# Attention's queries, keys and scores laid on 128 partitions instead of 96

## The chip, the cores and the metric

One core of one Trainium2 chip runs the kernel. The metric is the device time of one launch in microseconds; the times shown are those of whole executions, and beside them stands one execution that the hardware profiler recorded. TensorE does matrix products (a weight load and a matmul for each pass; a float32 product takes two such pairs), VectorE and ScalarE work on rows of partitions, GpSimd does a few small steps and indirect transfers.

## What is computed

One vision-transformer block on 32 images of 16 patches each: 512 tokens, 192 features, all in float32. Patches are embedded, a small state-space layer follows, then causal attention, then a mixture of 8 experts. What the change touches is the attention:

```python
def _attention(x, qkv_w, qkv_b, proj_w, proj_b):
    B, T, C = x.shape                       # 32 images, 16 tokens, 192 features
    H, D = (N_HEAD, C // N_HEAD)            # 12 heads of 16
    qkv = x @ qkv_w + qkv_b
    q, k, v = jnp.split(qkv, 3, axis=-1)
    ...
    scores = jnp.einsum('bhqd,bhkd->bhqk', q, k) / math.sqrt(D)
    causal = jnp.tril(jnp.ones((T, T), bool))
    scores = jnp.where(causal, scores, NEG_INF)
    attn = jax.nn.softmax(scores, axis=-1)
    y = jnp.einsum('bhqk,bhkd->bhqd', attn, v)
    y = y.transpose(0, 2, 1, 3).reshape(B, T, C)
    return y @ proj_w + proj_b
```

The reference then passes the normalised sum of this and its input to the router and the experts.

## The kernel before

The kernel is written engine by engine: each engine has a list of instructions that it works through in order, and semaphores tie the lists together. So the order around the change is written out by hand, and an instruction that waits holds up all that stands behind it in its engine's list.

Tokens come in four tiles of 128 (`NT`), in two groups `u` of two tiles each, which are 16 images or 256 tokens (`UN`). The 192 features are split in two halves of 96 (`HALF`), since a matmul contracts over at most 128 partitions. Heads go in pairs: a pair is 32 features, so 96 features are three pairs and 128 are four.

The attention runs in these steps:

- `layer_norm(1, ...)` on VectorE (L920 to L973) normalises the tokens; `transpose_normalised(1, u)` (L555 to L564) turns each group on TensorE, one transpose for each token tile and feature half. ScalarE (L479) and VectorE (L958) copy the two halves to `xT` with the norm's weight and bias.
- `query_or_key(kind, c, u)` (L655, its matmuls L659) computes queries (kind 0) or keys (kind 1) for feature half `c` and token group `u`. The first half is done for all tokens ahead of the scores, the second in between them. ScalarE (L485, L488) and VectorE (L1022, L1025) add the biases; the queries are written twice, masked to the one and the other head of a pair (`qx`).
- `values(t)` (L664, matmuls L667) computes the values of a token tile; VectorE adds their bias (`copy_values`, L1030).
- `scores(c, b)` (L671, matmuls L676) computes the scores of image `b`, half `c`: three matmuls of 32 rows by 32 columns over 16 keys, each on its own tile of the array and its own output partitions. Both halves of a group's 16 images land in one bank, 96 partitions by 512 columns; `s_acc` is raised after the second half. A mask matmul (L689) opens each bank. Queries and keys of the second half stand after images 1, 8, 15 and 22 of the first loop, values after 3, 11 and 19 of the second, and a filler (`keep_warm`, L553: a bfloat16 matmul of zeros over 512 columns whose result nobody reads) after images 0, 22, 25, 26 and 27.
- `shift(u)` (L1033) takes the greatest score off each row, ScalarE takes Exp (L506, L510), `normalise(u)` (L1042) divides by the sum. All three work on 96 by 512.
- `transpose_probabilities(u)` (L710, L716) turns the probabilities, ScalarE spreads them over both heads of a pair (`spread_probabilities`, L495), `attend(u)` (L720, L734) applies them to the values, `outputs_of_even_heads` (L502) and `outputs_of_odd_heads` (L1053) collect the result, and `project_attention(u)` (L745) projects it.

Lists around the change. VectorE: `copy_values(0)`, `shift(0)`, `copy_values(1)`, `normalise(0)`, `shift(1)`, `normalise(1)`, `outputs_of_odd_heads(0)`. ScalarE: Exp of group 0, `spread_probabilities` of tiles 0 and 1, Exp of group 1, `outputs_of_even_heads(0)`. TensorE behind the scores: 2 fillers, `transpose_probabilities(0)`, 6 fillers, `attend(0)`, 3 fillers, `transpose_probabilities(1)`, `project_attention(0)`, 1 filler, `attend(1)`.

Of the kernel before, what the change touches and what calls it, by code (L numbers as in the profile page):

```python
# [12 lines left out]
AX_X = mybir.AxisListType.X  # L13
# [19 lines left out]
PAIRS = HALF // PAIR  # L33
U = 2
# [68 lines left out]
WARM_AFTER_IMAGE = (0, 22, 25, 26, 27)  # L103


T_BANK = (((4, 5), (2, 3)), ((1, 2), (7, 0)), ((1, 2), (5, 6)))
# [21 lines left out]
def constants():  # L128
# [6 lines left out]
    c[:HALF, C_CM:C_CM + T] = np.where(np.arange(T)[None, :] <= (p[:HALF] % T)[:, None], 0.0, NEG)  # L135
# [12 lines left out]
def vit_block(nc, patches, tok_w, w_in, w_z, w_state, w_out, qkv_w, proj_w, gate_w, fc_w, pj_w,  # L148
              pp, qp, sp_par, rows, pj_b, consts, empty, out):
    ctx = ExitStack()  # L150
    with ctx:
# [15 lines left out]
        qpt = sb("qpt", [HALF, QP_W])  # L167
# [9 lines left out]
        qkvw = sb("qkvw", [HALF, 2, 3 * D])  # L177
# [16 lines left out]
        xT_one = sb("xT", [HALF + 1, 2, N])  # L194
        xT = xT_one[0:HALF, :, :]
# [7 lines left out]
        qbm = sb("qbm", [HALF, 2])  # L203
        kT = sb("kT", [HALF, 2, N])
# [4 lines left out]
        qx = flat_hid[0:HALF, 0:4 * N].rearrange("p (c b a q) -> p c b a q", c=2, b=B, a=2)  # L209
        px = flat_hid[:, 4 * N:4 * N + NT * HEADS * 2 * T].rearrange("p (t h a q) -> p t h a q", t=NT, h=HEADS, a=2)  # L210
        v = sb("v", [P, NT, D])
        top_score = sb("top_score", [HALF, 2 * UB])
        total = sb("total", [HALF, U, 2 * UB])
        prob = xc[0:HALF, 0:U, :]
# [51 lines left out]
        hmask = cst[0:HALF, C_HM:C_HM + 2]  # L266
# [153 lines left out]
        def _(act):  # L420
# [56 lines left out]
            for u in range(U):  # L477
                act.wait_ge(ln_T, 4 + 2 * u + 1)
                nc.scalar.activation(xT[:, 0, u * UN:(u + 1) * UN], bank[T_BANK[1][u][0]][0:HALF, 0:UN], ACT.Identity,  # L479
                                     scale=qpt[:, QP_L1W:QP_L1W + 1],  # L480
                                     bias=qpt[:, QP_L1B:QP_L1B + 1]).then_inc(xT_act, 1)
            act.wait_ge(qk_acc, 1)
            act.wait_ge(small_ready, 2)
            for a in range(2):
                nc.scalar.activation(qx[:, 0, :, a, :], bank[3][0:HALF, :].rearrange("p (b q) -> p b q", b=B),  # L485
                                     ACT.Identity, scale=hmask[:, a:a + 1], bias=qbm[:, a:a + 1]).then_inc(qx_act, 1)
            act.wait_ge(qk_acc, 4)
            nc.scalar.activation(kT[:, 1, :], bank[6][0:HALF, :], ACT.Identity,  # L488
# [28 lines left out]
            for u in range(U):  # L517
                act.wait_ge(ln_T, 8 + 2 * u + 1)
                nc.scalar.activation(xT[:, 0, u * UN:(u + 1) * UN], bank[T_BANK[2][u][0]][0:HALF, 0:UN], ACT.Identity,
                                     scale=qpt[:, QP_L2W:QP_L2W + 1],  # L520
                                     bias=qpt[:, QP_L2B:QP_L2B + 1]).then_inc(xT_act, 1)
# [23 lines left out]
        def _(pe):  # L545
# [9 lines left out]
            def transpose_normalised(n, u):  # L555

                for c in range(2):
                    for i in range(UT):
                        t = u * UT + i
                        if c == 0:  # L560
                            pe.wait_ge(ln_ready, n * NT + t + 1)
                        ins = nc.tensor.transpose(bank[T_BANK[n][u][c]][0:HALF, i * P:(i + 1) * P],
# [92 lines left out]
            def query_or_key(kind, c, u):  # L655

                at, n = kind * D + c * HALF, slice(u * UN, (u + 1) * UN)
                for k in range(2):
                    ins = mm(bank[3 + 2 * kind + c][0:HALF, n], qkvw[:, k, at:at + HALF], xT[:, k, n],  # L659
                             start=(k == 0), stop=(k == 1))  # L660
                if u == U - 1:
                    ins.then_inc(qk_acc, 1)

            def values(t):  # L664

                for k in range(2):
                    ins = mm(bank[(7, 0)[t // 2]][:, (t % 2) * D:(t % 2 + 1) * D], xT[:, k, t * P:(t + 1) * P],  # L667
                             qkvw[:, k, 2 * D:3 * D], start=(k == 0), stop=(k == 1))
                ins.then_inc(v_acc, 1)

            def scores(c, b):  # L671

                u, at = b // UB, c * UN + b % UB * T
                for i in range(PAIRS):
                    r = slice(i * PAIR, (i + 1) * PAIR)
                    ins = mm(bank[1 + u][r, at:at + T], qx[r, c, b, :, :].rearrange("p h q -> p (h q)"),  # L676
                             kT[r, c, b * T:(b + 1) * T], start=False, stop=(c == 1 and b % UB == UB - 1),
                             skip_group_check=True, tile_position=(i * PAIR, i * PAIR))
                if c == 1 and b % UB == UB - 1:
                    ins.then_inc(s_acc, 1)  # L680

            for kind in range(2):
                for u in range(U):
                    if kind == 0:
                        input_ready(1, u)
                    query_or_key(kind, 0, u)
            pe.wait_ge(cstb_ready, 1)
            for u in range(U):
                mm(bank[1 + u][0:HALF, :], cstb[0:HALF, C_ID:C_ID + HALF],  # L689
                   cstb[0:HALF, C_CM:C_CM + T].unsqueeze(1).to_broadcast([HALF, B, T]), start=True, stop=False,  # L690
                   skip_group_check=True)
            values(0)

            wide = {1: (0, 1, 0), 8: (0, 1, 1), 15: (1, 1, 0), 22: (1, 1, 1)}
            pe.wait_ge(qx_act, 2)
            pe.wait_ge(kT_dve, 1)
            for b in range(B):
                scores(0, b)
                if b in wide:
                    query_or_key(*wide[b])  # L700
            pe.wait_ge(qx_dve, 2)
            pe.wait_ge(kT_act, 1)
            for b in range(B):
                scores(1, b)
                if b in (3, 11, 19):
                    values((3, 11, 19).index(b) + 1)
                if b in WARM_AFTER_IMAGE:
                    keep_warm(bank[3], 1)

            def transpose_probabilities(u):  # L710

                pe.wait_ge(prob_ready, u + 1)
                for t in range(u * UT, (u + 1) * UT):
                    for c in range(2):
                        at = c * UN + t % UT * P
                        ins = nc.tensor.transpose(bank[PT_BANK[t]][:, c * HALF:(c + 1) * HALF], prob[:, u, at:at + P],  # L716
                                                  ident[0:HALF, 0:HALF])
                    ins.then_inc(p_T, 1)
# [191 lines left out]
        def _(dve):  # L910
# [9 lines left out]
            def layer_norm(n, src, added, summed=None, copied=None, affine=None, between=None):  # L920
# [31 lines left out]
                def transposed(u):  # L952
                    dve.wait_ge(ln_T, 2 * (U * n + u) + 2)
                    to, at = xT[:, 1, u * UN:(u + 1) * UN], bank[T_BANK[n][u][1]][0:HALF, 0:UN]
                    if affine is None:
                        V.tensor_copy(to, at).then_inc(xT_dve, 1)  # L956
                    else:
                        V.tensor_scalar(to, at, qpt[:, affine[0] + 1:affine[0] + 2], qpt[:, affine[1] + 1:affine[1] + 2],  # L958
# [62 lines left out]
            dve.wait_ge(qk_acc, 2)  # L1021
            V.tensor_scalar(kT[:, 0, :], bank[5][0:HALF, :], qpt[:, QP_KB:QP_KB + 1], None, ALU.add).then_inc(kT_dve, 1)  # L1022
            dve.wait_ge(qk_acc, 3)
            for a in range(2):
# [276 lines left out]
```

## Time and profile before

| | us |
|---|---|
| median of 3 runs | 138.09 |
| lowest, highest | 138.06, 143.71 |
| the profiled execution | 137.84 |
| its span, first to last instruction | 136.0 |

| engine | busy, us | share of the span |
|---|---|---|
| TensorE, matmuls | 126.0 | 93% |
| TensorE, weight loads | 96.8 | 71% |
| VectorE | 62.6 | 46% |
| ScalarE | 39.6 | 29% |
| GpSimd | 26.0 | 19% |

The weight loads overlap the matmuls. Matmuls are pipelined: one starts long before the one ahead of it has ended, so what a stretch costs is read from start to start. Times within the execution are microseconds from the span's start. The attention described above lies between about 35 and 70.

### The profile page before, as it was taken

How to read it: one execution, taken by the hardware profiler on the slowest of the kernel's cores; microseconds unless marked ns; L12 is line 12 of the kernel's file. 1: busy time of each engine (PE TensorE's matmuls, PEld its weight loads, DVE VectorE, ACT ScalarE, POOL GpSimd, SP SyncE). 2: the span in 40 equal slices, each digit the busy share in tenths (PEclk: the TensorE clock that was granted, in tenths of full speed). 3: DMA queues.
4: the chain of work that ended last, by engine and by line, in shares of the span. 5: the costliest groups of instructions: out<-in, count | busy, mean ns of one | idle time of the engine just before them, and what ended most of it. 6: DMA issues, size and time to landing. Idle time of an engine off the chain costs nothing.

```text
span 136.0 us, 3373 instructions
## 1 busy us (share of the span) xinstructions
PE 126.0 (93%) x1429; PEld 96.8 (71%) x1429; DVE 62.6 (46%) x201; ACT 39.6 (29%) x98; POOL 26.0 (19%) x31
## 2 busy tenths in 40 slices
PE   6999599989999999998898799999999999999991
PEld 2799187455477667555464399888998888899880
DVE  2005847927812416867576872401460154261562
ACT  0041114771440051342622400261405501615000
POOL 0000400000895000000220077700007152020000
PEclk9999999999999999999999999999999999999999
DMA  4999989999500000000348999919301011003503
GB/s 98 357 297 353 234 310 412 411 467 400 195 0 5 5 2 5 5 5 0 137 149 268 414 422 388 396 57 180 104 0 57 30 36 58 0 0 116 150 0 116
DMA packets 11776, 22.57 MB, mean 166 GB/s; under 512 B 3057, under 2 KB 7842, under 8 KB 11730
## 3 DMA queue, kind: packets, MB, share of 16 engines
q1 hardware_dynamic: 9344, 19.25, 40.1%
q10 hardware_dynamic: 1698, 1.36, 3.5%
q0 software_dynamic: 720, 1.75, 3.5%
q8 instruction: 11, 0.18, 0.5%
q14 instruction: 3, 0.02, 0.1%
HBM read 19.43 MB, written 4.26 MB: 174 GB/s over the span
## 4 chain that ended last, share of the span: by engine, by line
PE 75%; DVE 16%; issue 2%; ACT 2%; POOL 2%; DVEq 0%; POOLq 0%; ACTq 0%
PE bank L847 12%; PE bank L827 10%; PE bank L553 8%; PE bank L832 6%; PE bank L659 6%; PE bank L794 5%; DVE conv L1000 4%; PE bank L576 4%; PE bank L676 4%; PE bank L852 3%; PE bank L667 2%; PE bank L858 2%; PE bank L745 2%; PE bank L597 2%; PE bank L734 2%
## 5 line engine op out<-in xcount | busy, mean ns | idle before, releaser
L540 ACT ACTIVATE hid<-bank,ppt 128x160 f32<-128x160 f32 x48 | 14.5, 401 | 33.4 <-PE bank L832 33.4
L553 PE MATMUL bank<-zeros 128*128 128x512 bf16 x77 | 22.1, 407 | 1.2 <-DVE zeros L975 1.2
L847 PE MATMUL bank<-pjw,hid 128*128 128x192 f32 x96 | 17.2, 330 | 0.0
L847 PEld LDWEIGHTS bank<-pjw,hid 128*128 128x128 f32 x96 | 15.4, 190 | 0.7 <-issue 0.7
L380 POOL TENSOR_TENSOR rstd<-ve,cst 128x2 f32<-128x2 f32 x6 | 4.3, 725 | 59.3 <-DVE ve L942 40.9
L1172 DVE TENSOR_TENSOR conv<-bank,pjb 128x192 f32<-128x192 f32 x10 | 3.6, 357 | 25.1 <-PE bank L847 23.2
L553 PEld LDWEIGHTS bank<-zeros 128*128 128x128 bf16 x77 | 7.2, 101 | 8.3 <-issue 1.9
L415 POOL DMA_INDIRECT choice_out<-conv,put x7 | 6.7, 958 | 26.8 <-DVE put L1152 13.6
L407 POOL DMA_INDIRECT slot_rows<-tokw,to_row x8 | 8.0, 997 | 9.7 <-DVE to_row L1119 7.6
L827 PE MATMUL bank<-ssm,fcw 128*128 128x160 f32 x60 | 9.2, 303 | 0.0
L827 PEld LDWEIGHTS bank<-ssm,fcw 128*128 128x128 f32 x60 | 8.4, 190 | 0.3 <-issue 0.3
L659 PE MATMUL bank<-xT,qkvw 96*96 96x256 f32 x32 | 8.1, 390 | 0.0
L676 PEld LDWEIGHTS bank<-kT,hid 32*32 32x32 f32 x384 | 5.2, 107 | 3.7 <-issue 3.7
L794 PE MATMUL bank<-ssm,tokw 128*128 128x160 f32 x48 | 6.8, 301 | 0.6 <-DVE ssm L1107 0.6
L794 PEld LDWEIGHTS bank<-ssm,tokw 128*128 128x128 f32 x48 | 6.5, 190 | 1.1 <-DVE ssm L1107 1.1
L676 PE MATMUL bank<-kT,hid 32*32 32x16 f32 x384 | 6.6, 180 | 0.2 <-ACT kT L488 0.2
L1000 DVE SCALAR_TENSOR_TENSOR conv<-bank,ppt,conv 128x480 f32<-128x480 f32 (+2 forms) x9 | 6.0, 681 | 1.2 <-ACT conv L447 1.0
L576 PEld LDWEIGHTS bank<-tokw,pat 128*128 128x128 f32 x32 | 5.9, 213 | 0.7 <-DMA pat<-in_patches 0.7
L576 PE MATMUL bank<-tokw,pat 128*128 128x192 f32 x32 | 6.2, 358 | 0.0
L982 DVE TENSOR_TENSOR h<-bank,row 128x192 f32<-128x192 f32 x4 | 1.4, 347 | 9.8 <-PE bank L581 9.8
L659 PEld LDWEIGHTS bank<-xT,qkvw 96*96 96x96 f32 x32 | 4.8, 162 | 1.5 <-issue 0.2
L597 PE MATMUL bank<-xT,win 96*128 96x256 f32 (+1 forms) x24 | 5.6, 382 | 0.2 <-DVE xT L956 0.2
(141 smaller groups left out, 186.4 us busy)
## 6 DMA issues: line engine op xcount, KB each, us to landing
fcw<-in_fc_w SPq DMA_DIRECT2D x8, 768.0 KB, 9.0
pjw<-in_pj_w SPq DMA_DIRECT2D x8, 576.0 KB, 10.9
pat<-in_patches SPq DMA_DIRECT2D x6, 256.0 KB, 4.5
slot_rows<-in_empty SPq DMA_DIRECT2D x1, 1300.0 KB, 16.2
pat<-slot_rows SPq DMA_DIRECT2D x7, 130.0 KB, 2.6
choice_out<-zeros SPq DMA_DIRECT2D x1, 768.0 KB, 17.5
pjb<-in_pj_b SPq DMA_DIRECT2D x1, 768.0 KB, 3.6
pat<-choice_out SPq DMA_DIRECT2D x4, 192.0 KB, 3.9
```

Source lines behind the costliest of these rows:

```text
L407: nc.gpsimd.indirect_dma_start(out=slot_rows, out_offset=bass.IndirectOffsetOnAxis(ap=to_row[:, j:j + 1], axis=0), in_=xs[:, t, :], in_off ...
L540: nc.scalar.activation(hid[:, e % HB, f, :], bank[2 * (e % 2) + m][:, n * CAP:(n + 1) * CAP], ACT.Gelu, bias=ppt[:, PP_FCB + e * KF + f:PP ...
L553: mm(to[:], zeros_b[:, 0:P], zeros_b[:], start=True, stop=True)
L576: mm(bank[t][:, 0:D], pat[:, i, t * P:(t + 1) * P], tokw[:, i, :], start=(i == 0), stop=False)
L597: ins = mm(bank[(6 + m) % 8][:, n], win[r, c, m * P:(m + 1) * P], xT_one[r, c, n], start=(c == 0), stop=(c == 1))
L659: ins = mm(bank[3 + 2 * kind + c][0:HALF, n], qkvw[:, k, at:at + HALF], xT[:, k, n], start=(k == 0), stop=(k == 1))
L676: ins = mm(bank[1 + u][r, at:at + T], qx[r, c, b, :, :].rearrange("p h q -> p (h q)"), kT[r, c, b * T:(b + 1) * T], start=False, stop=(c = ...
L794: ins = mm(bank[INTO[e]][:, c * CAP:(c + 1) * CAP], xs[:, t, c * P:(c + 1) * P], oh[:, e, t, :], start=(t == 0), stop=(t == NT - 1))
L827: mm(to(f), fcw[:, e, 0, f * P:(f + 1) * P], xbT[e][:, 0, :], start=(f % (KF // 2) == 0), stop=False, skip_group_check=True)
L832: ins = mm(to(f), fcw[r, e, 1, f * P:(f + 1) * P], xbT[e][r, 1, :], start=False, stop=(n == KF // 2 - 1), skip_group_check=True, tile_posi ...
L847: ins = mm(to[:, 0:D], hid[:, first_e % HB, f, 0:P], pjw[:, first_e, f, :], start=(f == 0), stop=(f == KF - 1))
L1000: ins = V.scalar_tensor_tensor(sv[:, :, s:T], xv[:, :, 0:T - s], ppt[:, tap + TAPS - 1 - s:tap + TAPS - s], sv[:, :, s:T], ALU.mult, ALU.add)
```

## The change

Queries, keys and scores are laid out over 128 partitions. The features are split 128 + 64 instead of 96 + 96, for these steps only.

- The transposes of this norm give 128 features in the first part. The remaining 64 are produced by plain matmuls with the identity, twice, onto partitions 0 to 63 and 64 to 127. The weights of the last 64 input features are stored twice in the same way (`qkv_w`, 33% larger).
- `queries_and_keys(u)` computes output features 0 to 127 for a group: a product over 128 input features for queries and one for keys, then the two products over the last 64 input features as a row-tile pair, each on its own half of the array's rows. The biases are added group by group over 256 columns.
- `last_queries_and_keys()` computes output features 128 to 191, group 0 on partitions 0 to 63 and group 1 on 64 to 127. It stands behind the first scores. `values(i)` computes tile `i` of both groups, with a row-tile pair; both calls stand ahead of the second scores.
- There are three score groups of 128 partitions by 256 columns: `scores_first(0)` and `scores_first(1)` with four head pairs of a token group each, and `scores_second()` with the last two head pairs of both token groups. They are worked in the order 0, 2, 1 (`GROUPS`). No filler and nothing else stands in between their matmuls.
- ScalarE takes Exp of all three groups ahead of any spreading. VectorE's list becomes `shift(0)`, `last_queries`, `normalise(0)`, `copy_values(0)`, `copy_values(1)`, `shift(2)`, `normalise(2)`, `shift(1)`, `normalise(1)`, `outputs_of_odd_heads(0)`.
- `transpose_probabilities(u)` waits for group 2 and group `u`. It turns 128 rows and then 64 rows of each token tile.

The core of the diff:

```diff
-WARM_AFTER_IMAGE = (0, 22, 25, 26, 27)
+QK_BANK = ((3, 4), (5, 6))
+S_BANK = (1, 2, 5)
+GROUPS = (0, 2, 1)
...
+                        if n == 1:
+                            for g in range(2):
+                                ins = mm(bank[T_BANK[n][u][c]][g * LAST:(g + 1) * LAST, i * P:(i + 1) * P],
+                                         xh[:, t, P:D], ident, start=True, stop=True, skip_group_check=True,
+                                         tile_position=(0, g * LAST))
...
+            def queries_and_keys(u):
+                n = slice(u * UN, (u + 1) * UN)
+                pe.wait_ge(xT_act, U + u + 1)
+                for kind in range(2):
+                    mm(bank[QK_BANK[u][kind]][:, 0:UN], qkvw[:, 0, kind * D:kind * D + P], xT_all[:, 0, n],
+                       start=True, stop=False, skip_group_check=True)
+                pe.wait_ge(xT_dve, U + u + 1)
+                for kind in range(2):
+                    r = slice(kind * LAST, (kind + 1) * LAST)
+                    mm(bank[QK_BANK[u][kind]][:, 0:UN], qkvw[r, 1, kind * D:kind * D + P], xT_all[r, 1, n],
+                       start=False, stop=True, skip_group_check=True, tile_position=(kind * LAST, 0)).then_inc(qk_acc, 1)
+            def last_queries_and_keys():
+                pe.wait_ge(qx_act, 2)
+                pe.wait_ge(kT_dve, 1)
+                for kind in range(2):
+                    for u in range(U):
+                        mm(bank[QK_BANK[0][kind]][u * LAST:(u + 1) * LAST, 0:UN], qkvw[:, 0, kind * D + P:(kind + 1) * D],
+                           xT_all[:, 0, u * UN:(u + 1) * UN], start=True, stop=False, skip_group_check=True,
+                           tile_position=(0, u * LAST))
+                for kind in range(2):
+                    for u in range(U):
+                        side = (kind + u) % 2
+                        r = slice(side * LAST, (side + 1) * LAST)
+                        ins = mm(bank[QK_BANK[0][kind]][u * LAST:(u + 1) * LAST, 0:UN],
+                                 qkvw[r, 1, kind * D + P:(kind + 1) * D], xT_all[r, 1, u * UN:(u + 1) * UN],
+                                 start=False, stop=True, skip_group_check=True, tile_position=(side * LAST, u * LAST))
+                    ins.then_inc(qk_acc, 1)
...
+            def scores_first(u):
+                for b in range(UB):
+                    image = u * UB + b
+                    for i in range(FIRST):
+                        r = slice(i * PAIR, (i + 1) * PAIR)
+                        ins = mm(bank[S_BANK[u]][r, b * T:(b + 1) * T],
+                                 qx_first[r, image, :, :].rearrange("p h q -> p (h q)"),
+                                 kT_first[r, image * T:(image + 1) * T], start=False, stop=(b == UB - 1),
+                                 skip_group_check=True, tile_position=(i * PAIR, i * PAIR))
+                ins.then_inc(s_acc, 1)
...
+            queries_and_keys(0)
+            queries_and_keys(1)
             pe.wait_ge(cstb_ready, 1)
+            causal(0)
+            causal(1)
             pe.wait_ge(qx_act, 2)
             pe.wait_ge(kT_dve, 1)
+            scores_first(0)
+            last_queries_and_keys()
+            values(0)
+            values(1)
+            pe.wait_ge(qx_act, 2 * U)
+            causal(2)
             pe.wait_ge(qx_dve, 2)
             pe.wait_ge(kT_act, 1)
+            scores_second()
+            pe.wait_ge(kT_dve, 2)
+            scores_first(1)
...
-                pe.wait_ge(prob_ready, u + 1)
+                pe.wait_ge(prob_ready, U + u)
...
-            act.wait_ge(shifted, 1)
-            nc.scalar.activation(prob[:, 0, :], prob[:, 0, :], ACT.Exp).then_inc(exp_ready, 1)
+            for g in GROUPS:
+                exponentials(g)
             for t in range(NT // U):
                 spread_probabilities(t)
-            act.wait_ge(shifted, 2)
-            nc.scalar.activation(prob[:, 1, :], prob[:, 1, :], ACT.Exp).then_inc(exp_ready, 1)
...
+            shift(0)
+            last_queries()
+            normalise(0)
             copy_values(0)
-            shift(0)
             copy_values(1)
-            normalise(0)
+            shift(2)
+            normalise(2)
             shift(1)
             normalise(1)
```

## Rows read from the trace of the kernel before

**Rows 1.** The page: granted clock in tenths, the chain by engine, a group.

```profile
PEclk9999999999999999999999999999999999999999
...
PE 75%; DVE 16%; issue 2%; ACT 2%; POOL 2%; DVEq 0%; POOLq 0%; ACTq 0%
...
L676 PE MATMUL bank<-kT,hid 32*32 32x16 f32 x384 | 6.6, 180 | 0.2 <-ACT kT L488 0.2
```

**Rows 2.** The chain that ended last, attention: start us, us, what.

```profile
36.37 0.82 PE bank L562 x4
37.20 3.67 PE bank L659 x16
...
42.19 1.03 PE bank L659 x4
...
49.09 0.32 PE bank L553
...
56.63 0.33 PE bank L716 x4
56.96 1.30 PE bank L553 x6
...
58.33 0.38 PE bank L734 x18
```

**Rows 3.** The same chain in the first expert, full-height and half-height passes.

```profile
84.77 1.63 PE bank L827 x12
86.40 1.02 PE bank L832 x12
```

**Rows 4.** Timeline of TensorE: start us, us to the last end, instruction, count.

```profile
28.33 1.51 PE L611 MATMUL bank<-xc,wst 128*64 128x256 f32 x12 [0.52 <-ACT xc L453]
...
44.74 0.62 PE L676 MATMUL bank<-kT,hid 32*32 32x16 f32 x42
...
73.06 0.44 PE L772 MATMUL bank<-gatew,xT 96*32 96x8 f32 x32 [0.36 <-DVE xT L958]
```

**Rows 5.** Timeline of VectorE, same columns.

```profile
50.67 0.56 DVE L1030 TENSOR_TENSOR v<-bank,row 128x384 f32<-128x384 f32 x1 [4.29 <-PE bank L667]
...
53.17 0.69 DVE L1038 TENSOR_TENSOR xc<-bank,top_score 96x512 f32<-96x512 f32 x1
...
54.55 0.68 DVE L1045 TENSOR_REDUCE total<-xc 96x32 f32<-96x512 f32 x1 [0.23 <-ACT xc L506]
55.27 0.35 DVE L1046 RECIPROCAL total<-total 96x32 f32<-96x32 f32 x1
...
75.81 0.22 DVE L1103 TENSOR_REDUCE rank<-pos 128x8 f32<-128x64 f32 x1
```

**Rows 6.** Timeline of ScalarE, same columns.

```profile
39.18 1.44 ACT L485 ACTIVATE hid<-bank,qbm,cst 96x512 f32<-96x512 f32 x2 [1.60 <-PE bank L659]
...
48.02 0.68 ACT L488 ACTIVATE kT<-bank,qpt 96x512 f32<-96x512 f32 x1 [7.40 <-PE bank L659]
48.72 1.28 ACT L506 ACT_TABLE_LOAD   x1
53.89 0.63 ACT L506 ACTIVATE xc<-xc 96x512 f32<-96x512 f32 x1 [3.88 <-DVE xc L1038]
56.83 1.35 ACT L495 ACTIVATE hid<-bank,cst 128x192 f32<-128x192 f32 x4 [2.31 <-PE bank L716]
...
72.62 0.40 ACT L524 ACTIVATE tokw<-tokw 128x256 f32<-128x256 f32 x1
```

**Rows 7.** Windows: length, busy PE, PEld, DVE, ACT, POOL (count), clock, DMA share, GB/s.

```profile
14.00:17.00 3.00, 1.47 (x8) 0.68 (x7) 2.59 (x11) 0.38 (x1) 1.07 (x2) 1.00 0.96 242
...
56.40:58.40 2.00, 1.93 (x22) 0.98 (x26) 1.23 (x2) 1.57 (x5) 0.00 (x0) 1.00 0.00 0
58.40:62.10 3.70, 3.07 (x106) 1.83 (x106) 2.97 (x8) 1.94 (x7) 0.00 (x0) 1.00 0.02 4
62.10:67.40 5.30, 4.79 (x112) 2.83 (x112) 3.24 (x13) 1.63 (x6) 0.72 (x1) 1.00 0.11 44
```

More of the change, by code:

```diff
@@ L33 @@
 PAIRS = HALF // PAIR
+FIRST, SECOND = P // PAIR, LAST // PAIR
 U = 2
@@ L671, in scores @@
[L671 to L680, printed above, removed]
@@ new lines, in values, with to @@
+            def values(i):
+                def to(g):
+                    return bank[(7, 0)[g]][:, i * D:(i + 1) * D]
+                for g in range(U):
+                    t = g * UT + i
+                    mm(to(g), xT_all[:, 0, t * P:(t + 1) * P], qkvw[:, 0, 2 * D:3 * D], start=True, stop=False,
+                       skip_group_check=True)
+                for g in range(U):
+                    t, r = g * UT + i, slice(g * LAST, (g + 1) * LAST)
+                    mm(to(g), xT_all[r, 1, t * P:(t + 1) * P], qkvw[r, 1, 2 * D:3 * D], start=False, stop=True,
+                       skip_group_check=True, tile_position=(g * LAST, 0)).then_inc(v_acc, 1)
@@ new lines, in scores_second @@
+            def scores_second():
+                for b in range(UB):
+                    for i in range(U * SECOND):
+                        r = slice(i * PAIR, (i + 1) * PAIR)
+                        ins = mm(bank[S_BANK[U]][r, b * T:(b + 1) * T],
+                                 qx_second[r, b, :, :].rearrange("p h q -> p (h q)"),
+                                 kT_second[r, b * T:(b + 1) * T], start=False, stop=(b == UB - 1),
+                                 skip_group_check=True, tile_position=(i * PAIR, i * PAIR))
+                ins.then_inc(s_acc, 1)
@@ L701, in _ @@
+            causal(2)
             pe.wait_ge(qx_dve, 2)
             pe.wait_ge(kT_act, 1)
[L703 to L708, printed above, removed]
+            scores_second()
+            pe.wait_ge(kT_dve, 2)
+            scores_first(1)
             def transpose_probabilities(u):
-                pe.wait_ge(prob_ready, u + 1)
+                pe.wait_ge(prob_ready, U + u)
+                r = slice(u * LAST, (u + 1) * LAST)
@@ L713, in transpose_probabilities @@
                 for t in range(u * UT, (u + 1) * UT):
[L714 to L718, printed above, removed]
+                    at = t % UT * P
+                    nc.tensor.transpose(bank[PT_BANK[t]][:, 0:P], prob[:, u, at:at + P], ident)
@@ new lines, in shift, with normalise @@
+            def shift(g):
+                dve.wait_ge(s_acc, GROUPS.index(g) + 1)
+                scores = by_image(bank[S_BANK[g]][:, 0:UN])
+                step(V.tensor_reduce(top_score[:, g, :], scores, AX_X, ALU.max))
+                V.tensor_tensor(by_image(prob[:, g, :]), scores, top_score[:, g, :].unsqueeze(2).to_broadcast([P, UB, T]),
+                                ALU.subtract).then_inc(shifted, 1)
+            def normalise(g):
+                dve.wait_ge(exp_ready, GROUPS.index(g) + 1)
+                weights = by_image(prob[:, g, :])
+                step(V.tensor_reduce(total[:, g, :], weights, AX_X, ALU.add))
+                step(V.reciprocal(total[:, g, :], total[:, g, :]))
+                V.tensor_tensor(weights, weights, total[:, g, :].unsqueeze(2).to_broadcast([P, UB, T]),
```

136 lines of the change are left out of this document (63 added, 73 removed).

## The prediction, made before the changed kernel was run

> **What bounds the kernel now.** Read the page first: TensorE makes up 75% of the chain that ended last, and its granted clock stays at full speed, 2.4 GHz, over the whole span [rows 1]. Then read the chain in order of time. The attention stage runs from the second pair of transposes at 36.37 to the first matmul that applies the probabilities to the values (`attend`, L734) at 58.33, with TensorE as its link almost all the way [rows 2]. Everything behind 58.33 is left as it is by the diff (its waits, its fillers, its order), and is a chain again. So the question is when L734 starts in the new kernel; what comes off there comes off the end.
>
> The profiled execution took 137.84 us (span 136.0) where the median of the runs is 138.09, 0.25 more. Sums are made against 137.84 and then raised by 0.25.
>
> **Prices on TensorE.** A float32 pass over 256 columns costs 0.22 us (16 in 3.67), and four that interrupt the scores cost 1.03, so 0.15 goes to the change of array shape [rows 2]. In the experts, twelve full-height passes take 1.63 (0.136 each), and twelve half-height ones, which alternate between the upper and the lower 64 rows as the change's row-tile pairs do, 1.02: six pairs at 0.136 are 0.82, and 0.2 is left for the shape change [rows 3]. So a row pair costs what one pass costs. A pair side by side in columns does too: twelve passes of L611 end after 1.51, less the 0.38 that the last needs, over five steps: 0.226 a pair [rows 4]. I take 0.2 us per change of shape.
>
> A score matmul: 42 in 0.62 with 0.18 for the last is 10.7 ns each, 32 ns for a wave of three tiles [rows 1, 4]. Is 10.7 ns a price per instruction or 32 ns one per wave? L772 has waves of four tiles: 32 in 0.44, less 0.18, is 8.4 ns each, 34 a wave [rows 4]. So the wave has the price, and four tiles for three are a gain: 128 waves of three become 96 of four, 4.1 us become 3.2. The bound is 10.7 ns, no gain. The instruction count, 384, stays.
>
> Three row tiles write one bank in L676, each to its own partitions, and follow at 10.7 ns although one matmul lasts 180 [rows 1, 4]; nothing in that row lets a fourth be kept waiting. The Trainium skill, TensorEngine Tiling (Array Packing), Restrictions and Gotchas, speaks against it: different row tiles cannot access the same PSUM bank simultaneously. By that rule, the trace of before disagrees for three tiles; what it would make of four is rival 4.
>
> **The change, walked through.** *Transposes.* The second half becomes four plain matmuls per group (column pairs, two passes of 128 columns each), 0.44 us and shape changes, in place of two transposes of one pass each; so far a group's four take 0.82 from the first start [rows 2]. The first group's extra lies under the wait for the second group's rows; TensorE comes free at 37.4 instead of 37.2.
>
> *Queries and keys, features 0 to 127.* Per half of the images: four full passes 0.88, a shape change, one row pair of two passes 0.43, a shape change: 1.7. Two of them end at 40.8. Two masks of 256 columns instead of 512 add 0.25. The first half's ScalarE work (1.44 for two of 512 columns, about 1.0 for two of 256 [rows 6]) started at 39.2 and is done at 40.3, before 41.1: the scores don't wait.
>
> *First scores*: 32 waves, 1.05, and a shape change: 42.3. *Last queries and keys*: eight passes as column pairs, 0.88, a shape change, then four 64 by 64 tiles over two passes, 0.43 if all four overlap and 0.86 if two do, and a change: 44.0 to 44.4. *Values*: per call four passes of 192 columns, 0.65, a row pair 0.33 and 0.3 of shape changes; two calls 2.5: 46.6. Mask 0.2. *Second and third score groups*: 1.1 each: ready at 48.1 and 49.1. Before, interrupted seven times and with five fillers of 0.32 [rows 2], they ended at 56.1. TensorE alone would thus win 7 us. It doesn't set the end any more.
>
> *Behind TensorE.* The 512-column work becomes three rounds of 256. VectorE: a reduction 0.68 at 512 and 0.22 at 64 columns gives 0.42; a subtraction or product 0.69 at 512 and 0.56 at 384 gives 0.42; the reciprocal 0.35 for 32 columns, 0.17 to 0.35 for 16, taken as 0.22 [rows 5]. With 0.03 to 0.04 between dependent steps a shift is 0.88 and a normalisation 1.13. Exp: 0.63 at 512; a 256-column copy is 0.40; taken 0.42 [rows 6].
>
> The chain is: last keys out of TensorE 44.1, ScalarE's addition to them 0.5 (0.68 at 512), the load of the Exp table 1.28, which stands behind it in ScalarE's queue and before was hidden from 48.72 on [rows 6], Exp of group 0: 46.4. The scores of group 0 wait for this table since 43.3, and VectorE with them: everything behind `normalise(0)` on its queue is late, the two copies of the values, the shift of group 2, and through it PE. Then normalise(0) 1.13, the copies 1.05 (0.56 each, [rows 5]), shift(2) 0.88 (its scores are there since 48.1), Exp 0.47, normalise(2) 1.13: 51.1. TensorE transposes group 0 at 51.1 to 51.2, where it did at 56.63 [rows 2].
>
> From there to L734 before: 1.7 us, ScalarE spreading four times, 1.35 [rows 2, 6]. New: Exp of group 1 now stands ahead of the spreading on ScalarE, and waits for shift(1), 0.88, and takes 0.42. So the spreading starts 1.35 behind the probabilities, not 0.2 to 0.5, and L734 starts at 51.15 + 1.35 + 1.35 + 0.1 = 53.95. Transposes of mixed heights, 0.3 dearer, and the six fillers (1.30 [rows 2]) lie under this. Gain: 58.33 - 53.95 = 4.4.
>
> *Covered or nil.* The larger weight transfer and the 128-row parameters load long before use; the second group's probability transposes fall into TensorE's wait ahead of the projection, which works 3.07 of the 3.70 us there [rows 7]. The DMAs of the last four experts are issued after L734 and move with it.
>
> **Sum.** 137.84 - 4.4 = 133.45, plus 0.25: 133.7 us, 3.2% faster. Bounds of the unknown costs: four tiles overlapping only as two +0.4; score waves priced by the instruction +0.35; the transposes' pairs not overlapping +0.4; reciprocal -0.1 to +0.25; kinder overlap of shape changes -0.6. Its own range is 133.0 to 134.9.
>
> **Rivals.**
> 1. *The clock falls for a moment.* From 46.8 to about 51.2 TensorE will have scores of 16 columns on small tiles, two fillers and then some 1.5 us of nothing, and another 0.75 before L734. For this: before, a run of such small matmuls ends after some 0.6 us in a wide one [rows 4]. Against: from 14 to 17 it worked 1.47 of 3.00 us and kept its clock [rows 1, 7]. At 1.2 GHz the work from the transposes to the end of the first `attend` (1.93 busy, then about 2.1 [rows 2, 7]) would add its 4.0 once more, less fillers that the wait covers, some 2: 135.9, or 134.8 to 136.7 by where the fall comes.
> 2. *Slower: the same fall, but lasting through both groups.* The rows from 56.40 to 67.40 hold 1.93 + 3.07 + 4.79 = 9.8 us of TensorE's work [rows 7]; less the covered fillers, about 7.5 of them on the path, at half speed 141. It decides from 7.2 us of path work at 1.2 GHz (4.4 won, 2.8 over before). Against it are the fillers of `attend` and between the groups, which stay.
> 3. *The pairs don't overlap at 256 columns*, so the change doesn't do what its tiles are for. Up to the last keys this adds 0.43 twice and 0.86, 1.7 us: 135.4. Against: L832 and L611 [rows 3, 4].
> 4. *Four row tiles on one bank take turns*, each at the 32 ns of a wave. The first group's 128 instructions then take 4.1 us instead of 1.05, 3.05 more; the second group ends at 54.0 where VectorE is free for it at 51.5, 2.5 more: 139.3. Against: three tiles don't take turns [rows 4]. It is the rule of the Trainium skill's page on tiling above.
>
> **Chances.** Forecast 0.60, rival 1 0.20, rival 2 0.06, rival 3 (with other new waits of its size) 0.12, rival 4 0.02. About 2% either way can be told from no change, so the limit is 135.3: the forecast, a third of rival 1 and a third of rival 3 lie under it, 0.71; 0.21 within; rivals 2 and 4, 0.08, are slower. The range goes from the forecast's lower end up into rival 1, 133.0 to 136.4, and leaves out the slow cases and rival 1's tail.
>
> **What would show it.** In the changed profile: score instructions at 8 ns (right), 10.7 or 32; six-pass groups of L659's successor in 1.3 plus shape changes; ScalarE's table load directly behind the addition to the last keys with VectorE idle for about 1.3 us until `normalise(0)`; TensorE idle before the probability transposes at 51.1; L734 at 54.0 and not before Exp of group 1 has run; a granted clock of 1.0 between 47 and 56. A start of L734 later than 55 proves the walk wrong; a row of granted clock under 1.0 there makes rival 1 or 2 right.

## The result, and the profile after

| | before | changed |
|---|---|---|
| median of 20 executions, us | 138.05 | 137.57 |
| lowest | 137.46 | 136.45 |
| the profiled execution | 137.84 | 137.80 |
| its span | 136.0 | 136.0 |
| mean granted clock of the span | 0.999 | 0.975 |

The ratio is 0.9944, with a 95% interval of 0.9918 to 0.9970 (executions more than 1.5% above the fastest of their kernel are slow ones and are left out of every ratio): half a per cent faster, where 3.2% were forecast and 133.0 to 136.4 was the range. By the 2% bound it is no change.

On the page of the changed kernel look at the clock first: three slices of 3.4 us each under full speed, where [rows 1] had none. The chain has less TensorE (68% for 75%) and more "issue" (4% for 2%), time in which an engine waited for nothing that the profile shows. A further 5% are a transfer of the token weights in the first 10 us (`tokw`), far ahead of the attention.

```profile
PEclk9999999999999996589999999999999999999999
...
PE 68%; DVE 17%; DMA 5%; issue 4%; ACTq 2%; ACT 2%; POOL 1%; DVEq 0%
...
q8 instruction: 11, 0.18, 0.6%
```

The chain in order of time answers to [rows 2] (L744 and L755 are the first and the second scores, L572 a filler, L786 and L787 the probability transposes, L804 `attend`):

```profile
40.97 1.19 PE bank L744 x86
42.16 1.01 PE bank L705 x8
...
47.49 1.01 PE bank L755 x75
48.49 0.33 issue
48.82 0.34 PE bank L755 x17
...
49.19 0.91 PE bank L744 x64
50.10 2.45 issue
52.55 0.51 PE bank L744 x16
53.06 0.97 PE bank L572 x2
...
55.23 2.67 PE bank L572 x6
57.91 0.42 PE bank L804 x24
58.33 0.54 PE bank L572
58.86 0.78 PE bank L804 x42
```

In the middle of the third score group TensorE stands still for 2.45 us, and no semaphore holds it. A first, small stop of the kind, 0.33, is in the second group. Behind the long one everything on TensorE is slow: a filler takes 0.44 us and not 0.22.

The windows show when the clock went: 0.58 from 52 to 54 and 0.72 from 58 to 60 put the fall at 52.3, late in the long wait, and the return at 59.1. Columns as in [rows 7].

```profile
48.00:50.00 2.00, 1.67 (x186) 1.57 (x175) 1.63 (x4) 0.00 (x0) 0.00 (x0) 1.00 0.04 8
50.00:52.00 2.00, 0.10 (x10) 0.00 (x0) 1.23 (x4) 0.42 (x1) 0.00 (x0) 1.00 0.00 0
52.00:54.00 2.00, 1.45 (x25) 0.76 (x24) 0.85 (x2) 0.00 (x0) 0.00 (x0) 0.58 0.00 0
54.00:56.00 2.00, 2.00 (x8) 0.83 (x7) 1.10 (x3) 1.85 (x5) 0.00 (x0) 0.50 0.00 0
56.00:58.00 2.00, 2.00 (x25) 0.61 (x27) 0.00 (x0) 0.00 (x1) 0.00 (x0) 0.50 0.04 8
58.00:60.00 2.00, 2.00 (x90) 1.08 (x89) 0.00 (x0) 0.00 (x0) 0.00 (x0) 0.72 0.00 0
```

VectorE and ScalarE, which the walk had as the path, ran almost as walked. Their timelines:

```profile
51.35 0.42 DVE L1125 TENSOR_TENSOR xc<-xc,total 128x256 f32<-128x256 f32 x1
53.10 0.42 DVE L1116 TENSOR_REDUCE top_score<-bank 128x16 f32<-128x256 f32 x1 [1.33 <-PE bank L744]
```

```profile
44.57 0.47 ACT L509 ACTIVATE kT_second<-bank,qpt 128x256 f32<-128x256 f32 x1 [2.88 <-PE bank L712]
45.07 1.28 ACT L506 ACT_TABLE_LOAD   x1
46.36 0.42 ACT L506 ACTIVATE xc<-xc 128x256 f32<-128x256 f32 x1
...
54.57 1.43 ACT L516 ACTIVATE hid<-bank,cst 128x192 f32<-128x192 f32 x4
```

The probabilities of groups 0 and 2 were ready at 51.77 (51.1 in the walk). TensorE could not turn them before the third group, which stands ahead in its list, was through.

What is it that TensorE waits for? The page's queue q8 carries "instruction" packets: 11 of 0.18 MB in all, 16 KB each. TensorE works off 1,437 matmuls and as many weight loads in the span, 2,874 instructions, so a packet goes with some 260. In the DMA view of a short stretch such a packet is booked in the one slice out of 40 in which it starts. The stretch 49 to 53 of the changed kernel, slices of 0.1 us:

```profile
DMA  0000000007000000000000000000000000000000
...
q8 instruction: 1, 0.02, 1.8%
```

The transfer begins at 49.9, and TensorE goes on at 52.55. Before, the same view of 42 to 50 (slices of 0.2) has two of them, at 42.8 and 47.3, 4.5 us apart:

```profile
DMA  0000200000000000000000000020000000010000
...
q8 instruction: 2, 0.03, 1.4%
```

A run of score matmuls takes 1.26 us for 128 passes, which are 256 instructions. Theory S: the program is brought in by blocks of 256 instructions, here one in 3.7 us (48.82 to 52.55), and the new order runs through one in little over 1. The two waits stand 256 instructions apart: each comes after 106 of its group's 128 passes. Its rivals: A, the four row tiles on one bank stand still by themselves (rival 4 of the prediction, in another form); C, the clock alone.

### The profile page after: what moved, and what is told of

It reads as the page before. It is cut to its first block, busy times and chain, and to the rows that moved or that the text cites. A ratio compares the mean times of both kernels' runs of the same rounds, so it can differ in the third digit from the quotient of the medians.

```text
span 136.0 us, 3398 instructions
## 1 busy us (share of the span) xinstructions
PE 123.9 (91%) x1437; PEld 92.7 (68%) x1437; DVE 61.9 (46%) x207; ACT 40.4 (30%) x101; POOL 26.0 (19%) x31
## 4 chain that ended last, share of the span: by engine, by line
PE 68%; DVE 17%; DMA 5%; issue 4%; ACTq 2%; ACT 2%; POOL 1%; DVEq 0%
PE bank L917 12%; PE bank L897 10%; PE bank L902 6%; PE bank L572 6%; DMA tokw<-in_tok_w 5%; PE bank L864 5%; DVE conv L1071 4%; PE bank L922 3%; PE bank L928 2%; PE bank L815 2%; PE bank L804 2%; PE bank L626 2%; DVE st L999 2%; PE bank L744 2%; DVE xT L1131 2%
## 5 line engine op out<-in xcount | busy, mean ns | idle before, releaser
L572 PE MATMUL bank<-zeros 128*128 128x512 bf16 x72 | 22.0, 438 | 1.2 <-DVE zeros L1046 1.2
L572 PEld LDWEIGHTS bank<-zeros 128*128 128x128 bf16 x72 | 6.9, 106 | 9.2 <-issue 3.1
L640 PE MATMUL bank<-xc,wst 128*64 128x256 f32 x40 | 5.0, 387 | 0.7 <-ACT xc L466 0.5
L605 PEld LDWEIGHTS bank<-tokw,pat 128*128 128x128 f32 x32 | 5.2, 190 | 0.7 <-DMA pat<-in_patches 0.7
L1211 DVE TENSOR_SCALAR ssm<-bank,ppt 128x128 f32<-128x128 f32 x10 | 3.5, 405 | 4.5 <-PE bank L872 4.5
L897 PE MATMUL bank<-conv,fcw 128*128 128x160 f32 x36 | 5.5, 302 | 0.0
L605 PE MATMUL bank<-tokw,pat 128*128 128x192 f32 x32 | 5.5, 329 | 0.0
L902 PE MATMUL bank<-ssm,fcw 64*128 64x160 f32 x60 | 5.4, 313 | 0.0
```

The source lines that it names most:

```text
L572: mm(to[:], zeros_b[:, 0:P], zeros_b[:], start=True, stop=True)
L605: mm(bank[t][:, 0:D], pat[:, i, t * P:(t + 1) * P], tokw[:, i, :], start=(i == 0), stop=False)
L640: ins = mm(bank[to][u * SS:(u + 1) * SS, side * UN:(side + 1) * UN], wst[:, k, q * SS:(q + 1) * SS], xc[:, k, u * UN:(u + 1) * UN], start= ...
L897: mm(to(f), fcw[:, e, 0, f * P:(f + 1) * P], xbT[e][:, 0, :], start=(f % (KF // 2) == 0), stop=False, skip_group_check=True)
L902: ins = mm(to(f), fcw[r, e, 1, f * P:(f + 1) * P], xbT[e][r, 1, :], start=False, stop=(n == KF // 2 - 1), skip_group_check=True, tile_posi ...
```

## The experiments

Times are medians where there were several executions, with the ratio to the kernel before on the same chip. Where one execution is all there is, the text says so.

**1. Eight fillers among the scores.**

```diff
@@ scores_first, scores_second
+                    if u == 1 and b % 4 == 1:      # scores_second: if b % 4 == 1
+                        keep_warm(bank[3], 1)
```

> Theory S (instruction supply): TensorE's program arrives in blocks of 16 KB, 256 instructions; a next block is in hand about 3.7 us after the one ahead was entered, and a run of score matmuls uses one up in 1.05 us. Eight fillers of 0.32 us, one after every fourth image of the second and third score group, fill the wait: no wait of more than 0.8 us inside the scores (2.45 in the changed kernel), scores end at 52 to 53, granted clock 1.00 from 46 to 60, first attend matmul at 55.7 to 56.3, time 135.3 to 136.2. Rival A (the score matmuls themselves stand still, four tiles on one bank): the wait of 2.45 stays and the fillers come on top: scores end at 55 or later, no gain. Rival C (clock alone): the wait stays but the clock holds, first attend at about 56.

137.37 us, ratio 0.9891 (0.9834 to 0.9949). The long wait is gone; the longest in the third group is this one:

```profile
52.34 0.36 PE L744 MATMUL bank<-kT_first,hid 32*32 32x16 f32 x19 [0.25 <-issue]
53.02 0.30 PE L744 MATMUL bank<-kT_first,hid 32*32 32x16 f32 x13 [0.32 <-issue]
...
56.67 0.38 PE L808 MATMUL bank<-hid,v 32*32 32x64 f32 x24
```

The scores end at 53.9 and `attend` starts at 56.67, 0.4 later than expected. 2.6 us of fillers thus put off the end of the third group by 0.8 only: S, not A. The profiled execution took 136.16, with a clock of 1.00, like four more of the ten (136.2 to 136.7). The other five were at 0.975 to 0.987, the fastest of them 138.05. None of these was profiled, so whether a long wait stood in them isn't known.

**2. Half of the scores.** The kernel leaves out the scores of every second image in the second and third group, so only its time is of use.

```diff
-                for b in range(UB):
+                for b in range(0, UB, 2):          # second and third group
```

> Leaves out the scores of every second image in the second and third group (timing only): 128 passes fewer, 256 TensorE instructions fewer ahead of the place of the long wait. Theory S: a block's border still falls into the third group (instruction 961), with a wait of at most 0.5 us, and the border of the long wait (1217) comes only behind the scores: the 2.45 are gone, the scores end at 49 to 49.6, the probability transposes start at 51.8 to 52, first attend at 54.5 if the clock holds. Rival A (the array waits by place in the group, at the 106th pass or by image): a wait stays in the scores. If the clock falls here too, with no long wait in the scores, it falls for lack of work behind them, some 2 us until 51.8.

135.07 us in one execution. The timeline:

```profile
49.12 0.37 PE L744 MATMUL bank<-kT_first,hid 32*32 32x16 f32 x22 [0.30 <-issue]
...
51.70 0.33 PE L786 MATMUL bank<-cst,xc 128*128 128x128 f32 x1 [1.67 <-DVE xc L1125]
```

256 instructions fewer, and the long wait is not in the scores any more: S. TensorE then waits 1.67 us for VectorE, as the prediction's walk had it, and the granted clock of 52 to 54 is 0.68, a fall at 52.7. So even without a long stop in the scores the clock falls: rival 1 of the prediction, behind the place where it was looked for.

**3. 64 instructions more, far ahead.** Small matmuls in TensorE's wait at 14.

```diff
             keep_warm(bank[7], WARM["norm"])
+            for _ in range(8):
+                for i in range(4):                 # tile i: 32x32 zeros over 8 columns
```

> 64 more TensorE instructions (32 small bfloat16 matmuls of zeros on four tiles) in its wait ahead of the first norm's transposes, nothing else changed. Theory S: block borders lie 64 instructions, 32 passes, earlier in the scores: where the changed kernel stands still after 106 of 128 passes of the second group (0.33 us) and after 106 of 128 of the third (2.45), it now stands still after 74 of each; the waits themselves stay of that size. Rival A, and anything bound to an image, a bank or another engine's semaphore: still after 106.

136.33 us in one execution. The long wait moves:

```profile
48.01 0.81 PE L749 MATMUL bank<-kT_first,hid 32*32 32x16 f32 x72
50.83 0.94 PE L749 MATMUL bank<-kT_first,hid 32*32 32x16 f32 x54 [2.01 <-issue]
```

It comes after 74 passes of the third group (72 and two listed singly) instead of 106: 32 passes earlier, 64 instructions. That is the borders' place, and not an image's, a bank's or a semaphore's. The instruction transfer here starts at 48.4, and TensorE goes on at 50.83, 2.4 later. The second group's small wait did not move to its 74th pass but vanished, a miss. The transfer ahead of it began at 42.8, where in the changed kernel it began at 46.1; why so much earlier is not shown.

**4. The kernel before, with its second score loop in one piece.**

```diff
+            for t in range(1, NT):
+                values(t)
             for b in range(B):
                 scores(1, b)
-                if b in (3, 11, 19): ...           # values
-                if b in WARM_AFTER_IMAGE: ...      # fillers
```

> The kernel before, 96 partitions and waves of three, with the second score loop in one piece: its five fillers dropped, the three value tiles moved ahead of it. 192 passes, 384 instructions, follow in a row. Theory S: a border inside them brings an issue wait of 1.5 to 2.6 us in L676, though the layout is the old one. Rival A (four row tiles in one bank): no issue wait beyond 0.4. If the wait comes, the clock tells whether it falls behind a wait of this length here too.

138.95 us in one execution. Same wait, old layout:

```profile
50.60 2.13 PE L676 MATMUL bank<-kT,hid 32*32 32x16 f32 x183
54.57 0.39 PE L676 MATMUL bank<-kT,hid 32*32 32x16 f32 x9 [1.84 <-issue]
```

The clock goes to 0.78 in 52 to 54 and 0.50 in 54 to 56. The fall comes at 53.1, 0.4 into the wait. This rules out A: three tiles stand still as four do, where nothing stands in between their matmuls.

**5. Six fillers ahead of the third group.**

```diff
             pe.wait_ge(kT_dve, 2)
+            keep_warm(bank[3], 6)
             scores_first(1)
```

> The changed kernel with six fillers (1.3 us) in one piece ahead of the third score group. Supply theory: they cost nothing, since the border in the third group is not passed before about 52.5 anyway: its wait shrinks from 2.45 to about 1.1, the group still ends at 53.0 to 53.3; TensorE then never stands still for more than 1.2 us, and if the clock had fallen from the long wait it now holds: first attend at 55.9 to 56.4, span 134.0 to 134.6. By a theory in which the wait belongs to the scores, the fillers come on top: the group ends at 54.4 and nothing is won. If the clock falls all the same, fillers of this kind are not enough ahead of a wait of 1.1.

137.79 us, ratio 0.9970 (0.9932 to 1.0009).

```profile
50.81 1.03 PE L744 MATMUL bank<-kT_first,hid 32*32 32x16 f32 x100
52.56 0.43 PE L744 MATMUL bank<-kT_first,hid 32*32 32x16 f32 x28 [0.73 <-issue]
...
55.76 0.38 PE L805 MATMUL bank<-hid,v 32*32 32x64 f32 x24
...
59.31 0.32 PE L805 MATMUL bank<-hid,v 32*32 32x64 f32 x10 [1.62 <-issue]
```

The fillers are free: the group goes on at 52.56 with them and at 52.55 without. The clock holds up to there, and `attend` starts at 55.76, a little earlier than expected. Then the next border, now in `attend`, costs 1.62, and 1.2 behind it, at 60.5, the clock falls after all. The expected span of 134.0 to 134.6 was missed: the profiled execution took 139.68 (span 137.9), and the median is that of the changed kernel. Three of ten executions kept a clock of 1.00 and took 137.0 to 137.2.

**6. The third group late.** It goes behind the probability transposes of group 0, into the place of the six fillers.

```diff
-            scores_first(1)
-            keep_warm(bank[3], WARM["probabilities"])
+            keep_warm(bank[3], 12)
             transpose_probabilities(0)
+            scores_first(1)
             pe.wait_ge(v_ready, 2)
-            keep_warm(bank[3], WARM["spreading"])
```

Not shown: ScalarE's third Exp goes behind the first two spreadings.

> The third score group is moved from ahead of the probability transposes of group 0 to behind them, where the changed kernel has six fillers; twelve fillers stand ahead of the transposes; ScalarE takes the third Exp behind the first two spreadings. By the supply theory the third group then comes when its instructions have long arrived: no issue wait over 0.5 in it, transposes at 51.8 instead of 53.8, first attend at 53.6 to 54.1, clock 1.00, span 131.4 to 132.2, time 133.2 to 134.0, ratio 0.965 to 0.970. By the rival that four tiles on one bank stand still by themselves, the wait of 2.45 comes back inside the moved group: first attend at 56.

135.22 us, ratio 0.9823 (0.9774 to 0.9873). The group is whole, `attend` starts at 54.19, and a border falls into it:

```profile
53.04 1.26 PE L745 MATMUL bank<-kT_first,hid 32*32 32x16 f32 x128
54.19 0.38 PE L804 MATMUL bank<-hid,v 32*32 32x64 f32 x24
...
57.50 0.31 PE L804 MATMUL bank<-hid,v 32*32 32x64 f32 x8 [1.38 <-issue]
```

The time missed by 1.2 us for that wait of 1.38: the supply had been looked at up to the scores only. The clock stayed at 1.00 in all four executions, with twelve fillers where TensorE otherwise waits for VectorE.

**7. The second group early as well.** The Exp table is loaded by a one-element Exp ahead of the queries' biases. Not shown: the edit of experiment 6, with one filler where that has twelve; Exp of group 0 ahead of the last keys; and on VectorE `shift(2)` and `normalise(2)` ahead of the two copies of the values.

```diff
+            nc.scalar.activation(gap[0:1, 0:1], zeros[0:1, 0:1], ACT.Exp)
...
-            values(0)
-            values(1)
             causal(2)
             scores_second()
+            values(0)
+            values(1)
```

> As the late third group, and besides: the Exp table is loaded ahead of the queries' biases, Exp of group 0 stands ahead of the last keys, and the second score group goes ahead of the values. Supply theory: the second group starts at 45.2 instead of 47.4, but meets the border at instruction 961 after about 119 passes, at 46.3, and the block behind it is not in hand before 47.4 to 48.7: a wait of 1.1 to 2.4 us inside the second group, transposes at 50.5 to 51.5, first attend at 52.5 to 53.3. If the supply did not count, the second group would be done at 46.4 and the transposes would start about 49.5.

139.72 us in the profiled execution. The only other one took 290.85, its span 289.0 at a clock of 1.00; it has no trace and stays unexplained. The profiled one:

```profile
44.71 1.20 PE L757 MATMUL bank<-kT_second,hid 32*32 32x16 f32 x122 [0.45 <-DVE hid L1101]
48.41 0.24 PE L757 MATMUL bank<-kT_second,hid 32*32 32x16 f32 x6 [2.50 <-issue]
```

The wait came after 122 passes (119 expected) and ended at 48.41. The clock fell 0.8 behind its end, to 0.50 from 49.2 to 66.2, so that the values took up to 1.8 times their time and the transposes came at 53.5, which was not expected. An order that looks better on every engine's list is the slowest kernel of all, as far as one execution tells; the twelve fillers of experiment 6 are gone too, and no run tells their part in it.

**8. The same, with 224 instructions ahead** (`range(28)` in the edit of experiment 3).

> As the run with the second group early, with 224 more TensorE instructions (112 small matmuls of zeros on four tiles, about 1 us) in the wait ahead of the first norm. Supply theory: the borders then lie at 481, 737 and 993 of the old count, so the second group (724 to 980) meets its border at its start, where the block has been in hand, and runs without a wait over 0.3: done at 46.5, then the values; a wait for the next block falls into the values. First attend at 51.3 to 52.5, one us ahead of the run without the 224. If the border did not matter, both runs would show the second group alike.

132.47 us. And once more for the interval:

> The run with the border moved, once more, for an interval. Ratio 0.958 to 0.966, clock 1.00 in nearly all executions, since no wait of TensorE's behind 41 is longer than about 1 us.

132.44 us, ratio 0.9595 (0.9549 to 0.9642).

```profile
45.16 1.30 PE L762 MATMUL bank<-kT_second,hid 32*32 32x16 f32 x128 [0.87 <-DVE hid L1106]
...
48.75 0.49 PE L732 MATMUL bank<-qkvw,xT 128*128 128x192 f32 x2 [0.39 <-issue]
...
52.20 0.30 PE L751 MATMUL bank<-kT_first,hid 32*32 32x16 f32 x11 [0.26 <-issue]
52.36 0.38 PE L810 MATMUL bank<-hid,v 32*32 32x64 f32 x24
```

112 matmuls that compute nothing take 7 us off the one good execution of experiment 7. The second group now passes its border some 11 passes behind its start (counted back from the next), with the block in hand; the waits behind it are 0.39 and 0.26 (0.51 and 0.53 in the first run), and the clock was 0.997 or more in four of the six executions of the second run, 0.987 in the others. `attend` starts at 53.02 and 52.36 in the two traces, where 51.3 to 52.5 was expected.

**9. Values into the wait of 0.87.**

```diff
             causal(2)
+            values(0)
             scores_second()
-            values(0)
             values(1)
```

> As the border-moved run, with the first call of the values put into TensorE's wait (0.87 us) ahead of the second score group. There the probability transposes started at 50.3, bound by the values, where VectorE had the probabilities of groups 0 and 2 ready at 49.3. By the walk along the engines the second group starts 0.5 us later and the transposes at 49.5 to 50.0: span 130.0 to 130.5, 0.3 to 0.8 under that run. By the supply theory the border 993 of the old count now falls at the end of the second group (740 to 996), and the following block is in hand at the same time as there, about 49.1, so that the gain can be 0.3 only.

134.96 us, ratio 0.9661 (0.9613 to 0.9710): a loss, and outside both expectations. The instructions ahead of the border now flow without the 0.87, and the wait at the border is 2.02 instead of 0.39:

```profile
47.01 0.59 PE L732 MATMUL bank<-qkvw,xT 128*128 128x192 f32 x2
49.62 0.80 PE L732 MATMUL bank<-qkvw,xT 128*128 128x192 f32 x2 [2.02 <-issue]
```

It ends at 49.62, where the comparable one ended at 48.75 to 49.14; where that wait ends, at 49.6, the clock falls. It was 0.962 to 0.975 in all six executions.

**10. The changed kernel with the 224 ahead alone.**

> The changed kernel with the 224 instructions ahead and nothing else: the control for what moving the border alone does. Supply theory: borders at 481, 737, 993 and 1249 of the old count; the second group (748 to 1004) passes one near its end, the third (1006 to 1262) one near its end, after about 120 of 128 passes, 1 us behind the one before: the long wait stays, 2 to 2.6 us, the third group ends at 52.5 to 53.5, the clock falls again, the time is 136.3 to 138 (the 64 instructions gave 136.33). If moving the border were the whole of the gain, it would be near 134.

137.53 us, ratio 0.9933 (0.9898 to 0.9969), like the changed kernel itself. Its third group has the long wait after 122 passes or so:

```profile
54.45 0.29 PE L749 MATMUL bank<-kT_first,hid 32*32 32x16 f32 x6 [2.32 <-issue]
```

So moving the border gains nothing by itself; it makes room for the new order. The expected end of the group, 52.5 to 53.5, was missed: it ended at 54.7. The profiled execution (138.53) had its clock at 0.50 from 17.5 to 21.0 already, and its scores began 2.1 later. Its second fall came at 51.7, 0.4 ahead of the wait of 2.32.

## Why the prediction was wrong, step by step

*The prices on TensorE* held. The groups of queries and keys took 1.06 + 0.63 = 1.69 us (1.7 in the walk), the first scores with 128 passes 1.26 from first start to last end, so (1.26 - 0.18)/127 = 8.5 ns each, in four tiles on one bank. One matmul lasts 180 ns, so four row tiles do write one bank at a time. Rival 4 is out, and with it the rule of the Trainium skill's page TensorEngine Tiling (Array Packing), Restrictions and Gotchas, that different row tiles cannot access the same PSUM bank simultaneously, for tiles that write different partitions of it. The four 64 by 64 tiles overlap fully: in experiment 3 the eight passes of the last queries and keys take 0.66 to the last end, 0.4 of it the last pass. Rival 3 is out. In the changed kernel the same eight take 1.42, with a pause after the fourth:

```profile
43.10 1.42 PE L712 MATMUL bank<-xT,qkvw 64*64 64x256 f32 x8
```

*VectorE's and ScalarE's walk* held: table load at 45.07 directly behind the keys, probabilities at 51.77 where 51.1 was forecast; 0.3 of the difference are the earlier stop in the second group, which put its shift off.

*The step that failed* is "TensorE alone would thus win 7 us. It doesn't set the end any more." The third group was given 1.1 us and an end at 49.1; it ended at 53.1, for the most part by the pause of some 0.7 in the last queries and keys and the two waits of 0.33 and 2.45, of which the prediction has nothing, neither in the sum nor among the rivals. It priced instructions by what the array does with them and took it for granted that they are there.

*Rival 1*, the falling clock, had 0.20 and came true besides. It was priced as 2, and 2.5 is what it cost. Experiment 5 shows it: its third group ends where that of the changed kernel does, at 53.0, and with the clock at 1.00 `attend` starts at 55.76; at 1.2 GHz it starts at 57.91, 2.15 later. There ScalarE had spread the probabilities at 56.00, but the six fillers, a cover in the walk, ran until 57.91. And the first `attend` took 2.5 us from 57.91 instead of 2.1. "Against: from 14 to 17 it worked 1.47 of 3.00 us" was too weak an argument. From 50 to 52 it worked 0.10 of 2.00. (A slip in the sum: its upward bounds add to 1.4, which makes 135.1 and not 134.9. Nothing hangs on it.)

*The balance.* Forecast: `attend` at 53.95. The late third group puts it to 55.76 (experiment 5), 1.8; the clock puts it to 57.91, 2.15. With 0.4 of slow `attend` the odd heads' outputs (L1131) started at 60.81, where they did at 60.85 before: 4.4 us forecast, all gone within the attention stage, and the rest of the chain is as before.

*Shown and argued.* That the waits lie at borders 256 instructions apart, move with instructions put in far ahead, come in the old layout too and can be filled for nothing is shown (experiments 1 to 5 and 10). A count over all traces makes it stricter: number TensorE's weight loads from the first of the span, and every wait in this stretch that is put down to "issue" and exceeds what a change of array shape costs stands behind load 476, 604 or 732, to within one. It is 604 in the changed kernel and in experiments 1, 3, 4, 5, 8, 9 and 10, 476 in the changed kernel (the 0.33) and in 2, 5, 6 and 7, 732 in 5, 6, 8 and 10, whatever instruction stands there; the pause in the last queries and keys of the changed kernel is at 348. The steps are 128 loads, with their matmuls 256 instructions. C, the clock alone, is out: the wait of 2.45 began at 50.10, 2.2 ahead of the clock's fall.

That each ends with an instruction transfer is read from where these start: at 49.9 (changed kernel), 48.4 (experiment 3), 46.5 and 49.9 (experiment 8), and TensorE goes on at 52.55, 50.83, 48.75 and 52.20. In all the traces it is 2.2 to 2.9 us from the start of a transfer to the end of a wait. The fixed 3.7 us of theory S did not hold: from entering a block to going on behind the wait at its end it was 2.7 to 3.8 where it ended at load 604 or 732, but 6.8 up to the wait of 1.62 in experiment 5, and 4.9 to 5.2 at load 476. Why a transfer starts about 1 us behind one border (48.82, 49.9), and sooner or later behind another, is not settled; nor is how many blocks are held ahead.

What makes the clock fall is not shown. In the traces it falls within the wait of about 2 us or more (changed kernel, 3, 4), at its end (9), 0.8 behind it (7) or 0.4 ahead of it (10), and behind waits of 1.67 (2) and 1.62 (5). It holds where fillers stand in TensorE's idle time (6) or the waits are short (8, and the profiled execution of 1). Ahead of each fall there was also a dense run of small matmuls, and no run parts the one from the other.

## What to carry to other kernels

Count instructions, not only their time: where small matmuls on tiles follow each other in hundreds, ask how long 256 instructions last, and put wide work (values, projections) in between before taking fillers out, since the supply will put the pause there anyway, in one piece, and the clock may go with it. Then look at the next border too: in experiments 5, 6 and 9 what was won at one was lost, in part or whole, at the next. Where the profile shows "issue" in the middle of a loop of like instructions, look for the instruction queue in the DMA view of that stretch; a dose of idle instructions far ahead is a cheap test, and sometimes the cure. When a stage is made denser, its fillers are not a cost to be saved until the wait that they cover is known.

## What the runs showed of the hardware that was not expected

- TensorE's program comes in blocks of 256 instructions. When one is used up in 1.2 to 2.4 us, the next is not there for 1.8 to 2.5 us more: 2.45, 2.01, 1.84, 2.50, 2.02, 2.32 in six kernels. In the kernel before, no such wait shows in the scores; its transfers there start 4.0 to 4.5 us apart (42.8, 47.3, 51.6, 55.6).
- 224 instructions that do nothing made a kernel 7 us faster (139.72 in one execution, 132.47 in two, one after the other on one chip); in the order of the changed kernel they changed nothing (ratio 0.9933, where the changed kernel has 0.9944).
- With the same end of the scores, `attend` starts at 55.76 at 2.4 GHz (experiment 5) and at 57.91 with the clock at 1.2 GHz from 52.3 on (changed kernel): one fall costs 2.15 us up to there.
